# Eighth rows moved with their own chunk, a fifth scale-and-shift on GpSimd, image transfers issued by ScalarE, in a four-layer convolution kernel

## The chip, the cores and the metric

One core of a Trainium2 chip. The metric is device microseconds (us) of one execution of the program, lower is better. In the profile PE is TensorE (PEld its weight loads), DVE is VectorE, ACT is ScalarE, POOL is GpSimd, SP is SyncE, which issues DMAs here.

## What is computed

The input x is (16 images, 16 channels, 384, 384) in f32. Four layers of the same kind follow each other; each one is

```python
def layer(x, W):
    v = group_norm(x, groups=8)                       # no scale, no bias
    mask = (v >= 0)
    att = mask.reshape(b, 16, 3, 128, 3, 128).mean(axis=(3, 5)).reshape(b, 16, 9)
    att = 9 * softmax(att, axis=2) - 1
    att = 1 + sigmoid(att).reshape(b, 16, 3, 3)
    wmod = W[None] * att[:, None]                     # weights of their own for each image
    return x + conv3x3(v, wmod, padding=1)            # per image
```

So a layer needs the mean and variance of a whole image before it can be scaled, and the count of positive values before its weights exist.

## The kernel before

**Layout.** An image is cut into 12 chunks of 32 rows. A chunk holds 4 blocks of 8 rows; partition `16 * row + channel` holds one of the 8 rows of a channel, 4 x 384 values of it per chunk (128 x 1536). Two images are resident in SBUF, one in each buffer p. The kernel works through 64 phases, one per layer and image, with the two images taking turns: phase `8 * pair + q`, q = 0 to 7. A phase handles its image in chunks c = 0 to 11 and, beside it, prepares statistics, weights and first chunks of the other image. Phases q = 1 to 6 are called resident (the next image is already there), q = 7 and q = 0 arriving (the next image is still being loaded).

**A chunk's way.** ACT writes `normed` (scaled and shifted, f32, L319, two buffers) and then `stage` plane 0, the same value in f16 (L329). POOL subtracts the two (L597) into `stage` plane 1, so that both planes together hold the value at high precision. For the chunks in `POOLED`, here 4, 6, 8 and 10, POOL computes `normed` itself (L591). `stage` has 4 slots of one chunk. SP then moves the chunk into `ring`, in which the matmuls find rows in the order in which they need them, also with 4 slots. PE computes three windows of odd rows and three of even rows per chunk, 18 steps of 8 small matmuls, the even ones 8 steps behind the odd ones (L651), and DVE adds the result to the image in two parts (L402).

**The transfers of one chunk.** `move` (L221 to L242) waits for POOL (`low_done`, L224) and for the even windows of the chunk four before it (`even_step`, L226), whose slot it overwrites. Then it issues: rows 0 to 2 (L228), rows 3 to 6 (L229), and row 7, the eighth, which the ring needs one cell further on. That third transfer carries the last cell of the chunk before and three of its own (L231). For the chunk of slot 0 it is two transfers (L233, then L235 or L237) and two more that fill the ring's extra cell at its end (L238, L239), which the even windows of the chunk before need.

**Who waits.** PE starts the odd windows of a chunk when all of its transfers have landed (L719), the even windows when those of the next chunk have (L736), or, for slot 3, when the extra cell is filled (L738). ACT may overwrite a slot of `stage` when the transfers of the chunk three before have landed (L324, L326), since those still read one cell of it, and for slot 3 when the extra cell is filled too (L328).

**The order on the queues is written out.** In its iteration i, SP issues the store of chunk i - 2 (after DVE's write, L209 to L212) and the load of chunk i - 4 (after its store has landed, L216 to L219), in phases q = 6, 7 and 0 alone, and then the move of chunk i + 3. ACT in its iteration i runs squares for the statistics (L312) and normalises chunk i + 4. POOL handles chunk i + 4 too; in a resident phase it makes the new weights at i = 10 just before chunk 2 of the next phase, and copies them to where PE reads them at i = 11 just before chunk 3 (L576 to L584). DVE finishes the attention factors at i = 9 (L455).

Of the kernel before, what the change touches and what calls it, by code (L numbers as in the profile page):

```python
# [13 lines left out]
P = 128  # L14
B, C, H, W = 16, 16, 384, 384
L = 4
KK = 3
BR = P // C
NB = H // BR
CB = 4  # L20
NC = NB // CB
# [33 lines left out]
POOLED = (4, 6, 8, 10)  # L55
# [3 lines left out]
MOVES = (4, 3, 3, 3)  # L59
LAST = 2  # L60
# [35 lines left out]
def build(nc, x_in, dense_in, const_in, zero_in, out):  # L96
    with ExitStack() as ctx:
# [53 lines left out]
        moved = [sem(f"moved{i}") for i in range(SLOTS)]  # L151
        last_moved = sem("last_moved")
# [16 lines left out]
        sp_passed = sem("sp_passed")  # L169
        full_ready = sem("full_ready")  # L170
# [14 lines left out]
        def moved_by(c, k):  # L185

            turn, slot = divmod(c, SLOTS)
            return moved[slot], 16 * MOVES[slot] * TURNS * k + 16 * MOVES[slot] * (turn + 1)

# [14 lines left out]
        def _(sp):  # L204
            def sides(p, c, image, tensor):
                return tensor[bass.ds(image, 1), c, :, :].rearrange("i p x -> (i p) x"), chunk(p, c)

            def store(p, c, pair, k):
                sp.wait_ge(*evacuated(k, c))  # L209
                sp.sem_inc(sp_passed, 1)  # L210
                dram, sram = sides(p, c, 2 * pair + p, out)
                sp.dma_start(dram, sram).then_inc(stored[p][c], 16)  # L212

            def load(p, c, pair, first=False):
                if not first:
                    sp.wait_ge(stored[p][c], 16 * pair)  # L216
                    sp.sem_inc(sp_passed, 1)
                dram, sram = sides(p, c, 2 * pair + p, x_in)
                sp.dma_start(sram, dram).then_inc(loaded[p][c], 16)  # L219

            def move(k, c, first=False):  # L221
                done, slot = moved[c % SLOTS], CB * (c % SLOTS)
                sp.wait_ge(low_done, NC * k + c + 1)
                sp.sem_inc(sp_passed, 1)  # L224
                if not (first and c < SLOTS - 1):
                    sp.wait_ge(even_step, thirds(NW * k + KK * (c - SLOTS) + KK - 1))  # L226
                here = slice(slot, slot + CB)
                sp.dma_start(ring[32:P, 0, here, :], stage[0:48, :, here, :]).then_inc(done, 16)  # L228
                sp.dma_start(ring[:, 1, here, :], stage[48:112, :, here, :]).then_inc(done, 16)  # L229
                if slot:  # L230
                    sp.dma_start(ring[0:32, 0, here, :], stage[112:P, :, slot - 1:slot + CB - 1, :]).then_inc(done, 16)  # L231
                else:
                    sp.dma_start(ring[0:32, 0, 1:CB, :], stage[112:P, :, 0:CB - 1, :]).then_inc(done, 16)  # L233
                    if c == 0:
# [19 lines left out]
            def jobs_of(p, pair, more, ago):  # L254
                jobs = {}
                for c in range(NC):
                    at = c + STORE_AT - NC * ago
                    if 0 <= at < NC:
                        jobs.setdefault(at, []).append(("store", p, c, pair, ago))
# [546 lines left out]
```

## Time and profile before

| | |
|---|---|
| median of 3 runs | 4517.34 us (4513.06 to 4531.16) |
| profiled execution, its own time | 4519.07 us |
| its span, first to last instruction | 4517.3 us |
| granted TensorE clock, mean | 0.946 |
| busy share of the span | PE 77%, DVE 71%, ACT 72%, POOL 68% |
| DMA engines, share of busy time | 72.4% on the one queue of SP |
| SP's transfers | ring: 768 of 386.0 KB, 768 of 289.5, 576 of 96.5, 192 of 72.4, 576 of 24.1; image: 192 loads and 192 stores of 768.0 KB |

In the page's 40 slices the same figure comes back eight times, once per pair of images, with slices of low PE and high DMA share between others of high PE share. A phase begins where DVE starts on chunk 0 (every 24th instruction of L402); the stretches below are cut at such starts. "issue" as releaser means that the engine waited for nothing that the profile shows.

### The profile page before, as it was taken

What the parts mean: (1) busy time and instruction counts of PE and PEld (TensorE: products, weight loads), DVE (VectorE), ACT (ScalarE), POOL (GpSimd) and SP (SyncE); (2) the same over time, 40 slices, a digit from 0 to 9 for tenths busy, and PEclk for the clock granted to TensorE, in tenths of its full rate; (3) what the DMA queues carried; (4) which work ended last, traced back from release to release, by engine and by line L of the source; (5) the groups of instructions that cost most, each with busy time, mean ns of one, the idle gap of its engine ahead of it and who ended that gap; (6) DMA issues with size and microseconds to landing.
All of it is one profiled execution on the core that took longest, in us unless ns stands there. A gap on an engine that the chain in (4) does not pass through costs nothing.

```text
span 4517.3 us, 258705 instructions
## 1 busy us (share of the span) xinstructions
PE 3485.9 (77%) x111208; PEld 1838.6 (41%) x111208; DVE 3202.2 (71%) x5105; ACT 3249.3 (72%) x2390; POOL 3091.1 (68%) x2127
## 2 busy tenths in 40 slices
PE   4788668886778866788668886678866888668886
PEld 2444334443344433444334443344433444334443
DVE  8777577775677756777577775777757777487777
ACT  6888558884588855888558885688856788468875
POOL 4787557875578754788557785588745787457884
PEclk9999899998899988999989998999989999889999
DMA  7566985669856698566985669866697566976667
GB/s 251 142 159 162 307 249 150 160 159 296 254 149 159 158 303 251 146 159 162 310 250 148 165 163 309 242 150 162 174 310 229 149 158 176 308 232 154 162 186 247
DMA packets 316942, 921.39 MB, mean 204 GB/s; under 512 B 52256, under 2 KB 70816, under 8 KB 316704
## 3 DMA queue, kind: packets, MB, share of 16 engines
q1 hardware_dynamic: 316704, 919.40, 72.4%
q14 instruction: 233, 1.91, 0.1%
q8 instruction: 5, 0.08, 0.0%
HBM read 154.75 MB, written 150.99 MB: 68 GB/s over the span
## 4 chain that ended last, share of the span: by engine, by line
PE 39%; issue 21%; SPq 15%; DMA 10%; POOL 6%; DVE 5%; ACT 3%; POOLq 0%; DVEq 0%; ACTq 0%
PE ps L651 37%; DMA ring<-stage 10%; SPq L229 4%; SPq L233 3%; SPq L237 3%; DVE over L440 2%; POOL normed L591 2%; DVE image L402 2%; ACT dump L312 1%; SPq L228 1%; POOL stage L597 1%; SPq L231 1%; SPq L238 1%; POOL weights L584 1%; SPq L219 1%
## 5 line engine op out<-in xcount | busy, mean ns | idle before, releaser
L651 PE MATMUL ps<-ring,weights 64*32 64x512 f16 x110688 | 3407.1, 393 | 870.8 <-DMA ring<-stage 487.8
L597 POOL TENSOR_TENSOR stage<-normed,stage 128x1536 f16<-128x1536 f32 x768 | 2324.8, 3034 | 799.5 <-ACT stage L329 766.0
L651 PEld LDWEIGHTS ps<-ring,weights 64*32 64x32 f16 x110688 | 1758.1, 93 | 2427.3 <-issue 1743.7
L402 DVE SCALAR_TENSOR_TENSOR image<-ps,image 128x1024 f32<-128x1024 f32 (+1 forms) x1536 | 1435.0, 955 | 913.1 <-PE ps L651 898.0
L329 ACT ACTIVATE stage<-image,shift,scale 128x1536 f16<-128x1536 f32 x768 | 1289.7, 1684 | 906.9 <-DMA ring<-stage 885.8
L440 DVE TENSOR_SCALAR_CACHE_REDUCE over<-image,mean 128x2048 uint8<-128x2048 f32 x585 | 1370.9, 2343 | 11.5 <-DVE negmean L427 3.6
L312 ACT ACTIVATE dump<-image,center 128x3072 bf16<-128x3072 f32 x392 | 1111.9, 2837 | 60.6 <-issue 34.8
L319 ACT ACTIVATE normed<-image,shift,scale 128x1536 f32<-128x1536 f32 x512 | 850.9, 1662 | 220.6 <-POOL shift L558 170.9
L591 POOL TENSOR_SCALAR normed<-image,scale,shift 128x1536 f32<-128x1536 f32 x256 | 417.9, 1632 | 36.2 <-issue 36.1
L416 DVE TENSOR_REDUCE sums<-image 128x1 f32<-128x1536 f32 x205 | 351.8, 1746 | 21.5 <-issue 21.4
L584 POOL COPY weights<-wnext 128x128 f16<-128x128 f16 x384 | 106.1, 295 | 176.7 <-PE ps L651 161.1
L556 POOL TENSOR_TENSOR scale<-vareps,const 128x1 f32<-128x1 f32 x65 | 37.3, 574 | 144.5 <-DVE vareps L432 144.5
L402 DVE DVE_READ_ACCUMULATOR image<-ps,image 128x1 f32 x1536 | 127.8, 83 | 0.0
L426 DVE COPY mean<-ps 128x1 f32<-128x1 f32 x65 | 10.3, 158 | 152.4 <-PE ps L669 152.4
L542 POOL TENSOR_SCALAR link<-center,ssum 128x1 f32<-128x1 f32 x65 | 17.4, 268 | 125.7 <-DVE total L411 120.7
L677 PE MATMUL ps<-counts,const 128*128 128x12 f32 x130 | 28.7, 295 | 86.6 <-DVE over L440 86.6
L312 ACT ACTIVATION_READ_ACCUMULATOR dump<-image,center 128x1 f32 x392 | 73.6, 188 | 0.0
L677 PEld LDWEIGHTS ps<-counts,const 128*128 128x128 f32 x130 | 22.5, 216 | 116.5 <-DVE over L440 94.7
L563 POOL TENSOR_SCALAR att<-att 128x12 f32<-128x12 f32 x65 | 13.2, 202 | 76.4 <-DVE att L455 74.5
L445 DVE TENSOR_REDUCE top<-ps 128x1 f32<-128x12 f32 x65 | 11.1, 171 | 73.8 <-PE ps L678 73.8
L432 DVE TENSOR_SCALAR vareps<-ps 128x1 f32<-128x1 f32 x65 | 10.3, 158 | 71.1 <-PE ps L673 71.1
L669 PE MATMUL ps<-ssum,const 128*128 128x1 f32 x130 | 25.2, 263 | 40.1 <-DVE ssum L407 35.4
(38 smaller groups left out, 534.9 us busy)
## 6 DMA issues: line engine op xcount, KB each, us to landing
ring<-stage SPq DMA_DIRECT2D x768, 386.0 KB, 4.3
ring<-stage SPq DMA_DIRECT2D x768, 289.5 KB, 4.0
image<-x_dram SPq DMA_DIRECT2D x192, 768.0 KB, 7.6
out_dram<-image SPq DMA_DIRECT2D x192, 768.0 KB, 7.4
ring<-stage SPq DMA_DIRECT2D x576, 96.5 KB, 4.3
ring<-stage SPq DMA_DIRECT2D x192, 72.4 KB, 4.0
ring<-stage SPq DMA_DIRECT2D x448, 24.1 KB, 2.8
ring<-zero_dram SPq DMA_DIRECT2D x128, 24.1 KB, 2.8
```

Of the source, the lines that this page charges most:

```text
L229: sp.dma_start(ring[:, 1, here, :], stage[48:112, :, here, :]).then_inc(done, 16)
L233: sp.dma_start(ring[0:32, 0, 1:CB, :], stage[112:P, :, 0:CB - 1, :]).then_inc(done, 16)
L312: nc.scalar.activation(dump[:, :], img[p][:, SH * d:SH * (d + 1)], ACT.Square, bias=center[p][:, :], accum_out=squares[p][:, d:d + 1]).the ...
L319: nc.scalar.activation(normed[c % 2][:, :], chunk(p, c), ACT.Identity, bias=shift[p][:, :], scale=scale[p][:, :]).then_inc(normed_act, 1)
L329: nc.scalar.activation(staged(0, c), by_third(chunk(p, c)), ACT.Identity, bias=shift[p][:, :], scale=scale[p][:, :]).then_inc(high_done, 1)
L402: nc.vector.scalar_tensor_tensor(out=rows, in0=ps[:, bank + first:bank + end, :].rearrange("p j x -> p (j x)"), scalar=1.0 / WSCALE, in1=rows,
L416: nc.vector.tensor_reduce(sums[p][:, c:c + 1], chunk(p, c), AX.X, ALU.add).then_inc(fresh_summed, 1)
L440: nc.vector.tensor_scalar(over[:, :].rearrange("p (c x) -> p c x", x=CB * TW), region, mean[:, :], None, ALU.is_ge, ALU.add, accum_out=cou ...
L584: nc.gpsimd.tensor_copy(weights[half][:, :, taps], wnext[:, :, taps]).then_inc(ready, 1)
L591: nc.gpsimd.tensor_scalar(normed[c % 2][:, :], chunk(p, c), scale[p][:, :], shift[p][:, :], ALU.mult, ALU.add).then_inc(normed_pool, 1)
L597: nc.gpsimd.tensor_tensor(staged(1, c), by_third(normed[c % 2][:, :]), staged(0, c), ALU.subtract).then_inc(low_done, 1)
L651: yield nc.tensor.matmul(ps[32 * quad:32 * quad + 32, bank, :].rearrange("p (b w) -> p b w", w=TW), weights[half][HALF * half:HALF * half ...
```

## The change

- `move_edge` carries the eighth rows of a whole chunk, to the cells one further on, as one transfer with a semaphore of its own; for slot 3 this also fills the extra cell, and a second transfer brings the ring's first cell. SP issues it within the move of the next chunk: after the wait for the even windows, before the wait for POOL.
- The two other transfers keep their order. The rest of the extra cell (row 0 of the next chunk's first cell) comes third in the move of the slot-0 chunk.
- PE's odd windows wait for the two main transfers of their chunk; its even windows for the edge transfer of their own chunk and the main ones of the next, for slot 3 for the extra cell's.
- ACT overwrites a slot of `stage` after the main and edge transfers of the chunk four before, for chunks 8 and 0 also after the extra cell's.
- Chunk 2 joins `POOLED`.
- SP no longer issues loads and stores of images, other than the first loads. ACT does, at the start of iteration i: the store of chunk i - 2 after DVE's write, the load of chunk i - 4 after its store has landed.

```diff
-POOLED = (4, 6, 8, 10)
+POOLED = (2, 4, 6, 8, 10)
-MOVES = (4, 3, 3, 3)
-LAST = 2
+MOVES = 2
+EDGES = (1, 1, 1, 2)
+LAST = 1
...
+            def move_edge(c):
+                slot = c % SLOTS
+                done, cell = edge_moved[slot], CB * slot
+                sp.dma_start(ring[0:32, 0, cell + 1:cell + 1 + CB, :], stage[112:P, :, cell:cell + CB, :]).then_inc(done, 16)
+                if c == NC - 1:
+                    sp.dma_start(ring[0:32, 0, 0, :], zero_in).then_inc(done, 16)
+                    sp.dma_start(ring[32:64, 0, CELLS, :], zero_in).then_inc(last_moved, 16)
+                elif slot == SLOTS - 1:
+                    sp.dma_start(ring[0:32, 0, 0, :], stage[112:P, :, CELLS - 1, :]).then_inc(done, 16)
...
             def move(k, c, first=False):
-                done, slot = moved[c % SLOTS], CB * (c % SLOTS)
+                done, cell = moved[c % SLOTS], CB * (c % SLOTS)
+                here = slice(cell, cell + CB)
+                if not (first and c < SLOTS - 1):
+                    sp.wait_ge(even_step, thirds(NW * k + KK * (c - SLOTS) + KK - 1))
+                    sp.sem_inc(sp_passed, 1)
+                if not (first and c == 0):
+                    move_edge((c - 1) % NC)
                 sp.wait_ge(low_done, NC * k + c + 1)
                 sp.sem_inc(sp_passed, 1)
-                if not (first and c < SLOTS - 1):
-                    sp.wait_ge(even_step, thirds(NW * k + KK * (c - SLOTS) + KK - 1))
-                here = slice(slot, slot + CB)
                 sp.dma_start(ring[32:P, 0, here, :], stage[0:48, :, here, :]).then_inc(done, 16)
                 sp.dma_start(ring[:, 1, here, :], stage[48:112, :, here, :]).then_inc(done, 16)
-                if slot:
-                    sp.dma_start(ring[0:32, 0, here, :], stage[112:P, :, slot - 1:slot + CB - 1, :]).then_inc(done, 16)
...
+                if c and not cell:
+                    sp.dma_start(ring[32:64, 0, CELLS, :], stage[0:C, :, 0, :]).then_inc(last_moved, 16)
...
         @block.scalar
+            def store(p, c, own, k):
+                act.wait_ge(*evacuated(k, c))
+                act.sem_inc(act_passed, 1)
+                dram, sram = sides(p, c, 2 * own + p, out)
+                act.dma_start(dram, sram).then_inc(stored[p][c], 16)
+
+            def load(p, c, own):
+                act.wait_ge(stored[p][c], 16 * own)
+                act.sem_inc(act_passed, 1)
+                dram, sram = sides(p, c, 2 * own + p, x_in)
+                act.dma_start(sram, dram).then_inc(loaded[p][c], 16)
...
-                if c >= 3:
-                    act.wait_ge(*moved_by(c - 3, k))
+                if c >= SLOTS:
+                    act.wait_ge(*moved_by(c - SLOTS, k))
+                    act.wait_ge(*edge_moved_by(c - SLOTS, k))
...
-                if c % SLOTS == SLOTS - 1 and not (first and c < SLOTS):
-                    act.wait_ge(last_moved, 16 * LAST * (TURNS * k + c // SLOTS))
+                if c == 2 * SLOTS or c == 0 and not first:
+                    act.wait_ge(last_moved, 16 * LAST * (TURNS * k + c // SLOTS - 1))
...
                 for i in range(NC):
+                    transfer(pair, q, i, more)
...
-                            pe.wait_ge(moved[c], 16 * MOVES[c] * turns + 16 * MOVES[c])
+                            pe.wait_ge(moved[c], 16 * MOVES * turns + 16 * MOVES)
...
                                 if even_window % KK == 0:
-                                    after = even_window // KK + 1
-                                    if 0 < after < SLOTS:
-                                        pe.wait_ge(moved[after], 16 * MOVES[after] * turns + 16 * MOVES[after])
+                                    even_c = even_window // KK
+                                    pe.wait_ge(edge_moved[even_c], 16 * EDGES[even_c] * turns + 16 * EDGES[even_c])
+                                    if even_c < SLOTS - 1:
+                                        pe.wait_ge(moved[even_c + 1], 16 * MOVES * turns + 16 * MOVES)
                                     else:
                                         pe.wait_ge(last_moved, 16 * LAST * turns + 16 * LAST)
```

## Rows read from the trace of the kernel before

**Rows 1.** Busy time by stretch: phase q = 2, 6, 7, 0; last pair's 6, 7.

```profile
core 0: us, PE busy (x) PEld busy (x) DVE busy (x) ACT busy (x) POOL busy (x), PEclk, DMA share, GB/s
...
1334.70:1394.10 59.40, 51.24 (x1752) 28.18 (x1737) 43.99 (x77) 50.05 (x38) 48.19 (x34) 1.00 0.65 163
...
1575.50:1656.60 81.10, 57.68 (x1678) 27.53 (x1668) 48.49 (x77) 43.30 (x33) 50.60 (x34) 0.87 0.91 288
1656.60:1757.80 101.20, 67.41 (x1864) 32.12 (x1848) 59.93 (x85) 53.99 (x41) 44.10 (x32) 0.85 0.95 304
1757.80:1844.10 86.30, 59.03 (x1706) 29.34 (x1714) 65.20 (x91) 59.71 (x44) 54.18 (x36) 0.86 0.57 155
4373.50:4438.10 64.60, 50.09 (x1679) 25.80 (x1677) 48.50 (x78) 42.12 (x31) 48.08 (x33) 1.00 0.87 267
4438.10:4513.50 75.40, 53.84 (x1608) 26.42 (x1591) 59.39 (x85) 34.71 (x28) 32.79 (x22) 0.92 0.73 235
```

**Rows 2.** Waits, phases q = 1 to 5 (1278.1 to 1575.5): us, times, longest.

```profile
ACT stage L329 <- DMA ring<-stage: 45.4, 22, 3.2
...
PE ps L651 <- DMA ring<-stage: 19.7, 13, 3.0
```

**Rows 3.** Line L239 in the same five phases: who waited for it; its landing.

```profile
  PE ps L651: 17.6, 9
...
DMA to landing us min/median/max: 1.9/1.9/2.8
```

**Rows 4.** Timeline of SP at the start of phase q = 2.

```profile
1332.94 0.60 SPq L228 DMA_DIRECT2D ring<-stage  x1
...
1334.23 1.37 SPq L231 DMA_DIRECT2D ring<-stage  x1
1337.76 0.58 SPq L228 DMA_DIRECT2D ring<-stage  x1
...
1340.42 1.43 SPq L237 DMA_DIRECT2D ring<-stage  x1
...
1342.53 0.59 SPq L239 DMA_DIRECT2D ring<-stage  x1
```

**Rows 5.** Timeline of PE over the same boundary.

```profile
1327.17 4.49 PE L651 MATMUL ps<-ring,weights 64*32 64x512 f16 x144 [1.42 <-POOL weights L584]
...
1338.79 4.15 PE L651 MATMUL ps<-ring,weights 64*32 64x512 f16 x144 [0.81 <-DMA ring<-stage]
1344.57 2.40 PE L651 MATMUL ps<-ring,weights 64*32 64x512 f16 x80 [1.62 <-DMA ring<-stage]
```

**Rows 6.** Timeline of POOL over the same boundary, from DVE's last attention step.

```profile
1320.28 0.22 DVE L455 RECIPROCAL att<-att 128x12 f32<-128x12 f32 x1
...
1322.63 3.04 POOL L597 TENSOR_TENSOR stage<-normed,stage 128x1536 f16<-128x1536 f32 x1
1325.61 0.77 POOL L584 COPY weights<-wnext 128x128 f16<-128x128 f16 x3
```

**Rows 7.** Timeline: weights and PE where PE waits for them (end of q = 7).

```profile
1747.23 0.77 POOL L584 COPY weights<-wnext 128x128 f16<-128x128 f16 x3 [0.27 <-POOL wnext L574]
1747.66 10.04 PE L651 MATMUL ps<-ring,weights 64*32 64x512 f16 x288 [5.15 <-POOL weights L584]
```

**Rows 8.** The page's groups of instructions: the scale-and-shift on ACT and on POOL.

```profile
L319 ACT ACTIVATE normed<-image,shift,scale 128x1536 f32<-128x1536 f32 x512 | 850.9, 1662 | 220.6 <-POOL shift L558 170.9
L591 POOL TENSOR_SCALAR normed<-image,scale,shift 128x1536 f32<-128x1536 f32 x256 | 417.9, 1632 | 36.2 <-issue 36.1
```

**Rows 9.** Waits in phase q = 6 (1575.5 to 1656.6).

```profile
PE ps L651 <- DMA ring<-stage: 19.0, 10, 4.8
```

**Rows 10.** Issues in phases q = 6 and 7 (1575.5 to 1757.8): KB, us to landing.

```profile
ring<-stage SPq DMA_DIRECT2D x24, 386.0 KB, 7.3
```

**Rows 11.** Issues in phases q = 1 to 5, same columns.

```profile
ring<-stage SPq DMA_DIRECT2D x60, 386.0 KB, 4.3
```

**Rows 12.** Line L219, the load of a chunk, in phases q = 6 and 7.

```profile
L219 SPq DMA_DIRECT2D image<-x_dram x22: 351/1224/2844, 1593.9 to 1755.6; - x22
```

More of the change, by code:

```diff
@@ L204, in _, with load @@
         def _(sp):
[L205 to L216, printed above, removed]
+            def load(p, c):
+                sp.dma_start(chunk(p, c), x_in[p, c, :, :]).then_inc(loaded[p][c], 16)
@@ L254, in jobs_of @@
[L254 to L259, printed above, removed]
-                    at = c + LOAD_AT - NC * ago
-                    if more and 0 <= at < NC:
-                        jobs.setdefault(at, []).append(("load", p, c, pair + 1, ago))
-                return jobs
-            def both(a, b):
-                return {i: a.get(i, []) + b.get(i, []) for i in range(NC)}
@@ L268, in later, with phase @@
-            def later(pair, more):
-                for q in range(1, CYCLE - 2):
-                    phase(CYCLE * pair + q, {})
-                phase(CYCLE * pair + 6, jobs_of(0, pair, more, 0))
+                if c and not cell:
+                    sp.dma_start(ring[32:64, 0, CELLS, :], stage[0:C, :, 0, :]).then_inc(last_moved, 16)
+            def phase(k, first=False, more=True):
+                for i in range(NC):
+                    ahead = i + MOVE_AHEAD
+                    if ahead < NC or more:
+                        move(k + ahead // NC, ahead % NC, first and ahead < NC)
+                    elif ahead == NC:
+                        sp.wait_ge(even_step, thirds(NW * (PHASES - 1) + KK * (NC - SLOTS) + KK - 1))
+                        move_edge(NC - 1)
@@ L280, in _ @@
                 move(0, c, True)
[L281 to L283 removed]
+            phase(0, first=True)
             with sp.Fori(0, B // 2 - 1) as pair:
[L285 to L296 removed]
+                for q in range(1, CYCLE + 1):
+                    phase(CYCLE * pair + q)
+            for q in range(1, CYCLE):
+                phase(CYCLE * (B // 2 - 1) + q, more=q < CYCLE - 1)
             for p in range(2):
@@ L303, in _, with sides, transfer @@
         def _(act):
+            def sides(p, c, image, tensor):
+                return tensor[bass.ds(image, 1), c, :, :].rearrange("i p x -> (i p) x"), chunk(p, c)
+            def store(p, c, own, k):
[8 more added lines that the diff above has]
+                act.dma_start(sram, dram).then_inc(loaded[p][c], 16)
+            def transfer(pair, q, i, more):
+                for p, own, ago in {6: ((0, pair, 0),), 7: ((0, pair, 1), (1, pair, 0)), 0: ((1, pair - 1, 1),)}.get(q, ()):
+                    c = i - STORE_AT + NC * ago
+                    if 0 <= c < NC and not (isinstance(own, int) and own < 0):
+                        store(p, c, own, CYCLE * pair + q - ago)
+                    c = i - LOAD_AT + NC * ago
+                    if more and 0 <= c < NC and not (isinstance(own, int) and own < 0):
+                        load(p, c, own + 1)
             def square(p, d, n, life, *sources):
```

57 lines of the change are left out of this document (16 added, 41 removed).

## The prediction

> **What bounds the kernel now.** I cut the trace at the starts of phases and read busy time, clock and DMA share of each stretch first. There are two regimes. In a resident phase (q = 2, 59.4 us) PE is busy for 51.2 us at the full clock of 2.4 GHz, ACT for 50.1, POOL for 48.2, and the DMA engines are 0.65 busy [rows 1]. In phases q = 6 and 7, with the images' transfers, the phase takes 81.1 and 101.2 us, the DMA engines are 0.91 and 0.95 busy, and the mean granted clock is 0.87 and 0.85, so PE, which waits often, spends a part of them at 1.2 GHz. Phase q = 0 (86.3 us) has a DMA share of 0.57 and a DVE that is busy for 65.2 us: it is held by statistics of the new image, not by transfers.
>
> Next I asked who ended PE's waits. In the five phases q = 1 to 5, which take 1575.5 - 1278.1 = 297.4 us, PE waits 19.7 us for `ring` transfers, and ACT 45.4 us for the same [rows 2]. One line holds nearly all of PE's part: L239, the last piece of the ring's extra cell, with 17.6 us in 9 waits, though it lands 1.9 us after its issue [rows 3]. The timeline of SP says why. The move of chunk 4 begins at 1337.76 and L239 comes fifth, at 1342.53, behind L231 and its like, which hold the queue for 1.37 to 1.43 us each where L228 holds it for 0.60 [rows 4]. PE stops 1.62 us for it and resumes at 1344.57; shortly before, it had waited 0.81 us for the third transfer of chunk 3 [rows 5]. So the resident phases are paced by PE plus an avoidable order on SP's queue. In phases 6 and 7 the DMA engines themselves are nearly full, and the queue is only where this shows.
>
> **Part 1: the edge transfer.** Each resident phase has two slot-0 chunks inside it, and PE meets both. In the new order the slot-0 move issues L228, L229 and then the extra cell's piece: it starts 1.2 us after the move instead of 4.8. The edge pair of the chunk before (1.37 + 1.43 us of queue) goes ahead of the wait for POOL. At 1337.76 SP had been free since 1334.23 + 1.37 = 1335.60, so 2.2 of these 2.8 us fall into time in which SP waited anyway. The piece then lands near 1337.8 + 0.6 + 1.2 + 1.9 = 1341.5, against PE's wish at 1344.57 - 1.62 = 1342.95. Where SP waits for PE's even windows instead, all 2.8 us come after that wait: 2.8 + 1.2 + 1.9 = 5.9 us, and two chunks of PE's work (2 x 51.2 / 12 = 8.5 us) cover it. The even windows no longer wait for a third transfer of the next chunk, which is 0.6 us of queue earlier; that takes most of the 0.81. Of 19.7 us I take 16.7 away and leave 0.6 per phase, since DVE's writes are the next thing late. The deeper use of `stage` removes most of ACT's 45.4 us of waits. I count nothing for it, since what hides it is PE's own pace; it matters because POOL's next chunks come earlier and keep part 1 true.
>
> **Part 2: the fifth scale-and-shift.** ACT gives up 64 x 1.66 us, POOL takes 64 x 1.63 [rows 8]. Neither sets the pace: POOL would be busy 48.2 + 1.6 = 49.8 of a phase that I expect near 56.5, ACT 48.4. But chunk 2 stands at one sharp place. At the boundary POOL gets DVE's attention factors at 1320.28 + 0.22, makes weights, does chunk 2's subtraction (1322.63) and only then copies the weights at 1325.61 [rows 6]. PE had stopped at 1327.17 - 1.42 = 1325.75. The wait bears POOL's name, but the first of three copies ended at about 1325.61 + 0.26 = 1325.87, and PE resumed 1.30 us later. Where PE truly waits for weights it resumes at 1747.66, 0.17 us after the first copy's end [rows 7]. So some 1.1 us of this stop belong to PE's own loop and hide a late copy. The new operation plus a short handover puts the copies 1.8 us later, 0.7 us more than is hidden. This occurs at 5 boundaries of a pair (into q = 2 to 6; elsewhere POOL makes weights after the subtractions or PE comes later): +3.5 us. POOL's chunk 3 waits for PE's even windows before it and is not later against PE.
>
> Resident phases together: -16.7 + 3.5 = -13.2 us per pair, times 8 = **-106 us**. Bounds: all 19.7 gone and no late copy, -158; nothing gone and 1.8 us at each boundary, +72.
>
> **Part 3: images on ACT's queue.** SP loses 384 issues in all and three waits' worth of order. ACT gains them: 24 loads and 24 stores per pair. A load holds SP for 1.22 us at the median [rows 12]. In phase 7 ACT is busy for 54.0 of 101.2 us, so 24 such issues even at 1.22 us (29 us) lie in idle time; if ACT were full they would cost all of it. The store's wait for DVE at ACT's iteration i concerns chunk i - 2, six behind the one that ACT is about to scale, and only four chunks fit in `stage`, so it seldom comes last. What can be won is bounded by the DMA engines: at the same rate, fully busy, phase 6 would need 0.91 x 81.1 = 73.8 us and phase 7 0.95 x 101.2 = 96.1, which is -7.3 and -5.1. A main transfer lands after 7.3 us there and 4.3 in resident phases [rows 10, 11], and PE waits 19.0 us for the ring in phase 6 [rows 9]: there is demand to fill the gaps. I take this and 0.6 us in phase 0: -13 us, times the 7 pairs with loads = -91. The last pair stores only (64.6 and 75.4 us): -5. Together **-96 us**. Bounds: -42 per pair, if these phases fell to the last pair's 64.6 and 75.4; and above, a loss if ACT is held up (below).
>
> Which engine's queue helps is unknown from this trace, as it has one queue only. The Trainium skill's page "DMA: Bandwidth & Descriptors" ("Issuing engines are not separate DMA queues") says that all issuers share the same 16 DMA engines and that a second one saves issue time alone; by it part 3 would bring close to nothing. The same page ("Queues, rings and completion order") says that a DMA engine takes turns between queues packet by packet; by it ring transfers would no longer stand behind whole image transfers. No run so far tells between them.
>
> **The sum** is made against the profiled execution's 4519.1 us, 1.7 us above the median of the runs: 4519 - 106 - 96 = **4317 us**. About 0.5% (23 us) is what a measurement of this kernel can tell from no change.
>
> **Rivals.**
> - **Image phases do not move** (one pool of DMA engines, already 0.91 to 0.95 busy). For it: the shares. Against: PE's waits and the low clock there. Only part 1 and 2 remain: 4519 - 106 = 4413 us.
> - **Ring transfers overtake images.** Phases 6 and 7 then approach the last pair, whose image traffic is half: if they get two thirds of the way, (16.5 + 25.8) x 2/3 = 28 us per pair, 4519 - 106 - 7 x 28 - 5 = 4212 us. Against: the share leaves room for more bytes only if the engines get more efficient, and these would be lent from the image's arrival, which the next phase needs.
> - **The waits only change their name.** PE's ring waits turn into waits for DVE or POOL at the same places, and images stay: 4510 us, no change. For it: four engines are busy 44 to 51 of 59.4 us. Against: 8 us of every resident phase are idle on PE.
> - **Slower: ACT is held up by transfers.** Its place is ACT's iteration in phases 6 and 7: 54.0 / 12 = 4.5 us of work against a pace of 101.2 / 12 = 8.4. It decides when issues and waits for landed stores exceed 3.9 us per iteration. With two issues at the longest of L219, 2.84 us [rows 12], an iteration takes 10.2 us, 1.8 too long, 24 times per pair, 7 pairs: 302 us. Half of it is absorbed by the lead that ACT has; 4519 - 106 + 151 = 4564 us. Against: most issues are short, and a landed store is waited for two iterations after its issue.
>
> **How the numbers follow.** Forecast 0.50, image phases unmoved 0.17, ring overtakes 0.15, same 0.08, slower 0.10. The first three are faster by over 0.5%: 0.82. The range holds forecast, 4413 and 4212, which is 0.82 of the chance: 4205 to 4440, the margins taking in a resident part between half and all of the 19.7 us.
>
> **What the profile after would show.** Resident phases near 56.5 us; PE's ring wait there under 5 us per pair and none for the extra cell; PE's stop at the weights 2.1 us instead of 1.42, resumed 0.15 us after the first copy. POOL's count of scale-and-shifts 320, ACT's 448. Two DMA queues, phases 6 and 7 at a DMA share of 0.97 or more and 75 and 96 us long. I am wrong if resident phases stay above 58.5 us (another engine sets their pace), if ring landings in phases 6 and 7 rise above 9 us with PE waiting longer (images crowd the ring out), or if ACT shows long idle times before L329 that end with DVE or a landed store.

## The result and the profile after

| | before | after |
|---|---|---|
| median of 4 runs each | 4517.37 us | 4453.49 us (4431.85 to 4471.68) |
| ratio after / before, 95% interval | | 0.9852 [0.9803, 0.9900] |
| profiled execution, its span | 4519.07, 4517.3 | 4431.85, 4430.0 |
| granted TensorE clock, mean | 0.946 | 0.936 |

The change is faster by 1.5%, 64 us, where 200 were forecast (4317, range 4205 to 4440). The sign is right, and the size lies outside the range. The profiled execution is the lowest of its four runs, 21.6 us under their median, so the trace shows the change at its best.

The same four phases of the same pair as in [rows 1], q = 2, 6, 7 and 0, in the same columns:

```profile
1309.60:1367.10 57.50, 51.23 (x1752) 27.22 (x1739) 43.88 (x79) 48.41 (x37) 49.45 (x35) 1.00 0.71 167
1542.10:1621.20 79.10, 55.03 (x1678) 26.84 (x1673) 48.52 (x77) 40.63 (x30) 48.75 (x34) 0.91 1.00 318
1621.20:1717.80 96.60, 63.68 (x1769) 30.91 (x1761) 60.04 (x86) 51.66 (x39) 49.51 (x35) 0.86 0.91 301
1717.80:1801.90 84.10, 58.32 (x1811) 29.50 (x1803) 65.07 (x91) 58.85 (x43) 54.30 (x37) 0.88 0.61 157
```

The resident phase is 1.9 us shorter (2.9 were expected). Phases 6 and 7 are 2.0 and 4.6 us shorter, where 6 and 5 were expected, and that in the fastest run. In the resident phase PE and DVE are busy as long as before (51.2 and 43.9 us), so its gain is idle time. In phase 6 PE is busy 2.7 us less with as many matmuls, at a granted clock of 0.91 against 0.87; that is this pair, and over the whole execution PE is busy 3499.4 us, before 3485.9.

PE's waits in q = 1 to 5 (1252.4 to 1542.1, 289.7 us against 297.4), to be held against [rows 2]; then POOL's timeline and PE's at the boundary of [rows 5, 6]:

```profile
PE ps L652 <- POOL weights L585: 10.9, 6, 2.1
...
PE ps L674 <- POOL svar L553: 4.9, 4, 1.3
PE ps L652 <- DMA ring<-stage: 4.9, 9, 1.0
```

```profile
1295.46 1.63 POOL L592 TENSOR_SCALAR normed<-image,scale,shift 128x1536 f32<-128x1536 f32 x1
1297.25 3.03 POOL L598 TENSOR_TENSOR stage<-normed,stage 128x1536 f16<-128x1536 f32 x1 [0.16 <-POOL normed L592]
1300.21 0.76 POOL L585 COPY weights<-wnext 128x128 f16<-128x128 f16 x3
```

```profile
1300.65 5.93 PE L652 MATMUL ps<-ring,weights 64*32 64x512 f16 x144 [2.13 <-POOL weights L585]
1313.27 4.16 PE L652 MATMUL ps<-ring,weights 64*32 64x512 f16 x144 [0.37 <-DMA ring<-stage]
1317.80 2.40 PE L652 MATMUL ps<-ring,weights 64*32 64x512 f16 x80 [0.37 <-DMA ring<-stage]
```

The ring wait went from 19.7 to 4.9 us. The stop of 1.62 us at the slot-0 chunk is now 0.37. In its place the stop at the weights grew from 1.42 to 2.13 us: the new operation stands right before the subtraction and the copies. The timeline of SP at the start of q = 2 shows the new order of a slot-0 move, against [rows 4]: the edge pair of the chunk before (L220, L225), two main transfers, and the piece for the extra cell (L241) third, 1.3 us after the first main one.

```profile
1309.02 1.18 SPq L220 DMA_DIRECT2D ring<-stage  x1
1310.60 1.11 SPq L225 DMA_DIRECT2D ring<-stage  x1
1312.37 0.61 SPq L238 DMA_DIRECT2D ring<-stage  x1
1313.04 0.60 SPq L239 DMA_DIRECT2D ring<-stage  x1
1313.68 1.38 SPq L241 DMA_DIRECT2D ring<-stage  x1
```

So far this is the prediction's picture. The issues in phases q = 6 and 7 (1542.1 to 1717.8; the last number is the median from issue to landing) are not. PE's wait there follows them:

```profile
out_dram<-image ACTq DMA_DIRECT2D x24, 768.0 KB, 8.4
image<-x_dram ACTq DMA_DIRECT2D x23, 768.0 KB, 11.7
ring<-stage SPq DMA_DIRECT2D x24, 386.0 KB, 10.8
ring<-stage SPq DMA_DIRECT2D x24, 289.5 KB, 8.6
```

```profile
PE ps L652 <- DMA ring<-stage: 39.1, 15, 4.5
```

A main ring transfer lands after 10.8 us where [rows 10] has 7.3. PE's wait for the ring over both phases is 39.1 us; the same query on the kernel before gave:

```profile
PE ps L651 <- DMA ring<-stage: 34.7, 18, 4.8
```

The landing is one half of the sign that the prediction named for "images crowd the ring out". The other half, a longer wait of PE, shows in this pair but not in the mean: over the six middle pairs PE waits 40.4 us a pair for the ring in these two phases, against 39.6 before. (The kernel before still had its slow edge order; held against the new order without ACT's queue, below, the wait is longer.)

### The profile page after: what moved, and what is told of

Same layout as the page of the kernel before. It is cut to its first block, busy times and chain, and to the rows that moved or that the text cites. A ratio compares the mean times of both kernels' runs of the same rounds, so it can differ in the third digit from the quotient of the medians.

```text
span 4430.0 us, 260040 instructions
## 1 busy us (share of the span) xinstructions
PE 3499.4 (79%) x111208; PEld 1802.4 (41%) x111208; DVE 3198.7 (72%) x5105; ACT 3154.6 (71%) x2326; POOL 3187.7 (72%) x2191
## 4 chain that ended last, share of the span: by engine, by line
PE 40%; issue 18%; DMA 15%; DVE 11%; POOL 10%; SPq 5%; ACT 1%; DVEq 0%; POOLq 0%; ACTq 0%
PE ps L652 38%; DMA ring<-stage 14%; POOL stage L598 5%; DVE over L441 5%; DVE image L403 4%; SPq L238 2%; POOL normed L592 1%; SPq L239 1%; SPq L220 1%; DVE sums L417 1%; SPq L225 1%; PE ps L678 0%; PE ps L670 0%; POOL weights L585 0%; DMA ring<-zero_dram 0%
## 5 line engine op out<-in xcount | busy, mean ns | idle before, releaser
L652 PEld LDWEIGHTS ps<-ring,weights 64*32 64x32 f16 x110688 | 1723.7, 94 | 2382.6 <-issue 1663.2
L313 ACT ACTIVATE normed<-image,shift,scale 128x1536 f32<-128x1536 f32 x448 | 746.6, 1667 | 744.4 <-POOL stage L598 376.6
L592 POOL TENSOR_SCALAR normed<-image,scale,shift 128x1536 f32<-128x1536 f32 x320 | 520.9, 1628 | 16.8 <-issue 16.7
L330 ACT ACTIVATE att<-att 128x12 f32<-128x12 f32 x65 | 13.8, 212 | 70.6 <-DVE att L448 69.5
L674 PE MATMUL ps<-svar,const 128*128 128x1 f32 x130 | 26.5, 273 | 44.4 <-POOL svar L553 44.4
## 6 DMA issues: line engine op xcount, KB each, us to landing
ring<-stage SPq DMA_DIRECT2D x256, 24.1 KB, 3.9
ring<-zero_dram SPq DMA_DIRECT2D x128, 24.1 KB, 2.3
```

The costliest lines, as they stand in the source:

```text
L313: nc.scalar.activation(normed[c % 2][:, :], chunk(p, c), ACT.Identity, bias=shift[p][:, :], scale=scale[p][:, :]).then_inc(normed_act, 1)
L592: nc.gpsimd.tensor_scalar(normed[c % 2][:, :], chunk(p, c), scale[p][:, :], shift[p][:, :], ALU.mult, ALU.add).then_inc(normed_pool, 1)
L652: yield nc.tensor.matmul(ps[32 * quad:32 * quad + 32, bank, :].rearrange("p (b w) -> p b w", w=TW), weights[half][HALF * half:HALF * half ...
```

## The experiments

Each comparison is with runs of the kernel before on the same chip, in us, with a 95% interval of the ratio. "Pair" means the lengths of eight phases in a profiled execution, averaged over pairs 1 to 6 (counted from 0).

### The three parts one by one

**e1_edge_only**: the edge transfers, the waits of PE and the deeper use of `stage`; images stay with SP, four pooled chunks.

```diff
 # the kernel after, with the kernel before's:
+POOLED = (4, 6, 8, 10)
+store, load, jobs_of: on SP, in the order of before
```

> The edge transfers and their waits alone; four scale-and-shifts on POOL, images on SP's queue. Theory A (each part acts by itself, edge transfers are the gain and the fifth scale-and-shift takes some of it back): resident phases lose the 3.3 us of ring waits that the changed kernel lost, with no late weights and no wait for the variance, so near 56.5 us, and the image phases stay: -13 us per pair, 4519 - 8 x 13 = about 4410 us, faster than the changed kernel (4453). Theory B (the parts lean on each other: the edge order needs the relieved ACT and the relieved SP queue): resident phases no better than 58 us and a time of 4455 or more.

**e2_actq_only**: the kernel before with its images' loads and stores issued by ACT.

```diff
-SP:  store(p, c, pair, k - ago); load(p, c, pair)
+ACT: transfer(pair, q, i, more)
```

> The kernel before with images on ACT's queue alone. Theory A: image phases go as in the changed kernel (-6 us per pair, ring landings up from 7.3 to 9 us or more), resident phases unchanged at 59.5: 4519 - 7 x 6 = about 4477 us. Theory B (ring transfers crowded out are a loss by themselves, which the edge order hides): image phases longer than before, 4520 us or more.

**e3_pool5_only**: the kernel before with a fifth pooled chunk.

```diff
-POOLED = (4, 6, 8, 10)
+POOLED = (2, 4, 6, 8, 10)
```

> The kernel before with chunk 2's scale-and-shift on POOL alone. Theory A: the weights come 1.8 us later, 0.7 us of it uncovered, and POOL's variance is later: +0.7 to +1.5 us at 5 boundaries per pair, 4545 to 4580 us. Theory B: ACT is the engine that needs relief, so that this alone is a gain: under 4510 us.

**e4_edge_actq**: the kernel after without the fifth pooled chunk.

```diff
-POOLED = (2, 4, 6, 8, 10)
+POOLED = (4, 6, 8, 10)
```

> The changed kernel without the fifth scale-and-shift. Theory A: PE's stop at the weights back to 1.42 us, its wait for the variance back under 0.8: 1.2 us less at 5 boundaries in 8 pairs, -48 us, about 4405 us. Theory B: ACT with chunk 2 and the image transfers is too full: no faster than the changed kernel, 4450 us or more.

| | median | ratio |
|---|---|---|
| before, same chip | 4521.95 | |
| e1_edge_only | 4356.32 | 0.9639 [0.9614, 0.9663] |
| e2_actq_only | 4567.41 | 1.0105 [1.0086, 1.0124] |
| e3_pool5_only | 4570.92 | 1.0107 [1.0090, 1.0124] |
| e4_edge_actq | 4416.94 | 0.9778 [0.9759, 0.9797] |

One part gains and two lose. The edge transfers alone are worth 166 us, more than the whole change. The images on ACT's queue cost 45 us alone and 61 on top of the edges, so they lose with the old edge order as well as with the new one. The fifth scale-and-shift costs 49 alone, and 0.9852 against 0.9778 (0.0074, or 33 us) in the change.

Phases q = 6 and 7 of e1, then of e4 (pair as above, columns as above):

```profile
1513.90:1590.00 76.10, 57.98 (x1675) 27.31 (x1658) 48.38 (x77) 43.76 (x33) 48.18 (x34) 0.87 0.96 309
1590.00:1683.40 93.40, 63.81 (x1824) 30.55 (x1816) 59.93 (x85) 51.58 (x38) 46.30 (x32) 0.87 0.97 328
```

```profile
1531.10:1610.30 79.20, 56.97 (x1678) 27.25 (x1663) 48.34 (x78) 41.03 (x31) 46.81 (x33) 0.87 0.99 314
1610.30:1709.10 98.80, 61.59 (x1744) 30.05 (x1736) 60.09 (x87) 52.46 (x39) 47.66 (x33) 0.88 0.90 297
```

With SP issuing everything, the DMA engines are already 0.96 and 0.97 busy: most of the gaps that Part 3 wanted to fill with a second queue were filled by the edge order. The issues in the same two phases of e1, then of e4, and PE's wait for the ring in each:

```profile
ring<-stage SPq DMA_DIRECT2D x24, 386.0 KB, 7.3
ring<-stage SPq DMA_DIRECT2D x24, 289.5 KB, 6.6
...
PE ps L668 <- DMA ring<-stage: 27.5, 16, 4.5
```

```profile
ring<-stage SPq DMA_DIRECT2D x24, 386.0 KB, 11.2
ring<-stage SPq DMA_DIRECT2D x24, 289.5 KB, 8.9
...
PE ps L652 <- DMA ring<-stage: 41.2, 14, 5.3
```

Averaged over pairs, phases 6, 7 and 0 are 3.0, 2.9 and 3.6 us longer in e4 than in e1, and the resident ones are the same. The pair shown is the one in which e1's PE waits least: over the six middle pairs its wait for the ring in phases 6 and 7 is 34.7 us a pair in e1 and 42.7 in e4. Over the whole profiled execution it is 341.6 and 418.6 us. PE is also busy 33.8 us longer in e4 (3491.4 against 3457.6) with as many matmuls, at a mean granted clock of 0.938 against 0.952.

In e2, over the kernel before, the main transfers kept their 7.3 us; what landed later there were the small pieces for the ring's ends, 8.4 us for 24.1 KB against 3.1. PE's wait for the ring over the whole execution is the same (489.3 us, before 487.8). What grew is PE's busy time, by 35.7 us with as many matmuls (mean clock 0.924, before 0.946), and its wait for weights (182.1 us, before 148.9). So late ring transfers are not the whole account of what ACT's queue costs. e2's phase 6 is 0.98 busy; its phase 7, in the same columns, is less busy than the 0.95 of before:

```profile
1669.10:1768.50 99.40, 59.55 (x1616) 27.76 (x1608) 55.54 (x81) 48.30 (x36) 42.89 (x32) 0.78 0.86 274
```

The traces show a second thing. In phase 7 of e4 the DMA share is 0.90 and not 0.97, because for a while no engine has work. ACT's timeline there, and then one stretch of it in the columns of [rows 1]:

```profile
1656.12 2.07 ACTq L286 DMA_DIRECT2D image<-x_dram  x1
1673.90 1.68 ACT L313 ACTIVATE normed<-image,shift,scale 128x1536 f32<-128x1536 f32 x1 [21.68 <-POOL shift L559]
1674.45 0.34 ACTq L280 DMA_DIRECT2D out_dram<-image  x1
1675.04 0.36 ACTq L286 DMA_DIRECT2D image<-x_dram  x1
```

```profile
1669.60:1675.30 5.70, 4.77 (x146) 2.37 (x146) 5.63 (x10) 1.40 (x1) 2.28 (x3) 1.00 0.00 1
```

ACT waits 21.7 us for `shift`, the statistics of the next image, before it can scale that image's first chunk, and the image transfers of its next iteration stand behind this wait. In the kernel's order ACT handles chunk i + 4 in iteration i and SP moves chunk i + 3, so ACT meets the next image one iteration earlier than SP does; SP would have issued one more store and load first. The store of 1674.45 had been ready since DVE's write ended at 1670.90, and the load of 1675.04 since its chunk's earlier store landed at 1658.30. From 1669.60 to 1675.30 the DMA share is 0.00.

| | e1 | e6 | e9 | e4 | e12 | e13 |
|---|---|---|---|---|---|---|
| images on ACT's queue | none | loads | stores | both | both | both |
| time over e1, by ratios, us | | none | 19 | 63 | 59 | 61 |
| all DMA engines idle in phase 7, us a pair | 0.1 | 0.5 | 2.2 | 6.1 | 6.0 | 7.2 |

(e6, e9, e12 and e13 follow below; the last row is the mean over pairs 1 to 6 in the profiled execution, and it is 0.4 in the kernel before, 8.7 in e2 and 4.6 in the kernel after.) Idle engines and cost go together over the runs of the table; e2, on the old edge order, idles more than e4 and loses less (45 us). Seven pairs of 6 us would be 42 of the 61 us, an estimate from e4's row, if each idle us were a lost one. That is not shown: in e4 ACT's wait for `shift` is itself longer than in e1 (19.4 to 23.8 us a pair against 13.6 to 15.2), as PE comes later to the matrix product that it needs. No run issues the images from ACT ahead of this wait.

For the fifth scale-and-shift, phases q = 2 and 4 of the fourth pair, e3 and then the kernel before:

```profile
1914.00:1975.70 61.70, 52.70 (x1752) 29.20 (x1743) 44.00 (x77) 48.93 (x37) 50.13 (x35) 0.97 0.63 157
...
2037.30:2098.80 61.50, 52.56 (x1752) 28.26 (x1746) 44.00 (x77) 48.55 (x37) 49.77 (x35) 0.97 0.62 157
```

```profile
1900.60:1960.20 59.60, 51.36 (x1752) 28.40 (x1751) 44.09 (x79) 50.16 (x38) 48.27 (x34) 1.00 0.65 162
...
2020.00:2079.80 59.80, 52.70 (x1752) 28.11 (x1751) 44.02 (x77) 50.34 (x38) 48.37 (x34) 0.97 0.65 162
```

The phases are 1.7 to 2.1 us longer, and PE is busy 1.3 us longer with the same number of matmuls wherever the granted clock is 0.97, that is, where a part of the phase ran at 1.2 GHz instead of 2.4. Of the 30 resident phases q = 1 to 5 in the six middle pairs, 19 have such a piece in e3, 5 in the kernel before, 8 in e2, 11 in the kernel after, and none in e1 and e4. Each of these pieces begins within 1.3 us of the end of a stop of PE of 1.95 to 3.0 us. For e3 (phase q = 2) and then for the kernel before (phase q = 4), the stop and the clock behind it:

```profile
1966.81 5.92 PE L651 MATMUL ps<-ring,weights 64*32 64x512 f16 x144 [2.11 <-POOL weights L584]
...
1967.50:1970.90 3.40, 3.40 (x72) 1.64 (x65) 2.01 (x5) 2.23 (x3) 1.27 (x4) 0.50 0.85 210
```

```profile
2029.94 6.36 PE L651 MATMUL ps<-ring,weights 64*32 64x512 f16 x160 [1.95 <-DMA ring<-stage]
...
2030.70:2034.10 3.40, 3.40 (x79) 1.42 (x63) 1.78 (x2) 0.83 (x1) 2.51 (x2) 0.50 0.83 206
```

In e3 17 of the 19 pieces stand at the stop for weights (2.1 us), in the kernel after all 11. In the kernel before and in e2 they stand at stops for the ring, and none at the 1.4 us stop for weights. In e1 and e4 no stop of PE in these phases is longer than 1.5 us. Not every long stop has a piece behind it: 17 of 30 weights stops in e3 do, and 11 of 30 in the kernel after. So a late copy costs twice: its 0.7 us, and in many phases 1.3 us of slower matmuls.

### Which side of ACT's queue costs

Two theories were open. In one, ACT itself is held up, by the waits that precede each transfer or by the issues. In the other, two queues share the DMA engines in another way than one, to the ring's cost. A third, which these runs were not made for, is the reverse of the first: the transfers are held up by ACT, as its timeline above shows.

**e5_ghost_waits** (on e1): ACT executes all the waits for its transfers, but SP issues them.

```diff
+ACT, in transfer(pair, q, i, more), at the start of iteration i:
+                act.wait_ge(*evacuated(k, c))
+                act.wait_ge(stored[p][c], 16 * own)
```

> Edge transfers alone, images issued by SP, but ACT also executes each wait that the change gives it (DVE's write of chunk i - 2, the landed store of chunk i - 4) without issuing anything. Theory A (images on a second queue crowd the ring out, ACT's order costs nothing): as edge transfers alone, 0.964 of before, about 4356 us. Theory B (ACT, held in order by those waits, supplies the ring late): as edge transfers with images on ACT, 0.978 of before, about 4417 us.

**e6_loads_on_act** (on e1): loads from ACT, stores from SP. **e9_stores_on_act** (on e1): the reverse.

```diff
+e6: ACT: load(p, c, own + 1)                     SP: store
+e9: ACT: store(p, c, own, CYCLE * pair + q - ago)    SP: load
```

> Edge transfers alone, only the loads issued by ACT, the stores by SP. Theory A: half of the image traffic is taken out of the ring's line, so about half of the 61 us are lost: 4375 to 4400 us, ring landings in phases 6 and 7 between 7 and 9 us. Theory B: the wait for a landed store is the worse of the two on ACT, so nearly all of it: 4405 us or more.

> Edge transfers alone, only the stores issued by ACT, the loads by SP; the counterpart of loads on ACT (0.962). Theory A (the loss comes when all image transfers have left the ring's line, whichever they are): no loss here either, 4340 to 4365 us, ratio near 0.963. Theory B (it is the stores on ACT's queue that cost): 4400 us or more, ratio near 0.977.

| | median | ratio | before |
|---|---|---|---|
| e5_ghost_waits | 4353.33 | 0.9629 [0.9613, 0.9646] | 4523.45 |
| e6_loads_on_act | 4348.84 | 0.9618 [0.9602, 0.9634] | 4523.45 |
| e9_stores_on_act | 4375.66 | 0.9682 [0.9653, 0.9712] | 4515.95 |

ACT's execution of the waits costs nothing. This clears ACT's own work, but not the third theory, as SP issues the transfers in e5. Loads alone on ACT cost nothing either (the main ring transfers land after 8.5 us). Stores alone cost 0.0043, some 19 us, beside e1 in another group of runs, which is just over the noise of the two ratios; both together cost 61. In e9 the main transfers land after 8.7 us, hardly later than in e6, so the landing does not tell a case that costs from one that doesn't. PE's ring wait over the whole execution does order them: 341.6 us in e1, 356.8 in e6, 369.9 in e9, 418.6 in e4.

**e10_small_act** (on e4) and **e11_small_sp** (on e1): all image transfers but the first loads carry a sixteenth of the columns. Issues and waits are all there, the traffic isn't. Both leave out the rest of each image, so they compute on other values; each was run twice.

```diff
-                dram, sram = sides(p, c, 2 * own + p, out)
+                dram, sram = (side[:, 0:CH // 16] for side in sides(p, c, 2 * own + p, out))
```

> Edge transfers with images on ACT, but each later load and store carries a sixteenth of the chunk's columns (the rest of the images is not moved), so that issues and waits stay and the traffic goes. Theory A (the loss is contention between the transfers): equal to the same cut with images on SP, within 10 us. Theory B (the loss is ACT's time for issuing): 30 to 60 us slower than that.

> Edge transfers alone, images on SP, each later load and store cut to a sixteenth of the columns (the rest of the images is not moved). All theories: the image phases without image traffic, phase 6 near 58 us and phase 7 near 72: about 4356 - 7 x (18 + 20) = 4090 us. The pair with the run before it tells what the queue costs without traffic.

Measured: 4030.57 us, 0.8920 [0.8887, 0.8954] with ACT's queue; 4107.63, 0.9091 [0.9057, 0.9125] with SP's. Phases q = 6 and 7 of e10, then of e11:

```profile
1428.00:1485.80 57.80, 50.71 (x1687) 27.05 (x1680) 47.83 (x78) 41.88 (x31) 46.95 (x33) 0.97 0.77 184
1485.80:1560.70 74.90, 55.36 (x1736) 28.62 (x1728) 59.54 (x87) 52.78 (x40) 48.01 (x34) 0.89 0.62 148
```

```profile
1449.00:1509.30 60.30, 49.32 (x1678) 25.14 (x1662) 47.95 (x77) 42.09 (x31) 47.64 (x33) 1.00 0.73 167
1509.30:1592.10 82.80, 57.52 (x1752) 28.45 (x1744) 59.57 (x85) 54.43 (x42) 47.77 (x34) 0.90 0.62 141
```

This is the sharpest pair. Without the bytes, ACT's queue is 77 us faster than SP's, mostly in phase 7; with them it is 61 slower. Issuing from ACT relieves SP as Part 3 said, and the issues do not hold ACT up. The loss needs the bytes: it lies in how the transfers share the DMA engines, or in how late ACT issues them when there is much to move; this pair of runs doesn't tell which. Between e1 and e11, phases 6 and 7 shrink by 15.8 and 10.6 us in the pair shown (15.7 and 13.1 over the six middle pairs): that is what the traffic costs there.

### How the transfers share the engines

**e7_quarters** (on e4): each image transfer as four of a quarter of the columns, so that its rows are 1536 bytes long and not 6144.

```diff
-                act.dma_start(dram, sram).then_inc(stored[p][c], 16)
+                for x in range(0, CH, CH // 4):
+                    act.dma_start(dram[:, x:x + CH // 4], sram[:, x:x + CH // 4]).then_inc(stored[p][c], 16)
```

> Edge transfers with images on ACT, each image transfer cut into four of a quarter of the columns, so packets of 1536 bytes instead of 6144 beside the ring's 3088. Theory A, if the DMA engines take turns packet by packet: the ring's share grows, its landings in phases 6 and 7 fall from 9 and 11 us to 8 or less, and the time falls below 4417, to about 4385 us. Theory B: four times the issues on ACT and more packets, no gain: 4425 us or more.

Measured: 4566.03 us, 1.0093 [1.0075, 1.0111]. Phases q = 6 and 7, then issues over both:

```profile
1568.90:1657.20 88.30, 58.36 (x1678) 28.05 (x1668) 47.74 (x77) 35.86 (x27) 45.26 (x32) 0.83 0.95 277
1657.20:1770.50 113.30, 63.17 (x1752) 30.05 (x1744) 59.97 (x86) 58.12 (x42) 49.47 (x35) 0.77 0.90 263
```

```profile
ring<-stage SPq DMA_DIRECT2D x24, 386.0 KB, 7.3
ring<-stage SPq DMA_DIRECT2D x24, 289.5 KB, 5.6
```

Ring transfers land as fast as in e1 again (7.3 and 5.6 us), so the rows of the other queue's transfers bear on how long they take. But the busy engines moved 277 and 263 GB/s instead of 314 and 297, in 33378 packets over both phases instead of 14240, and ACT had four times the issues. The phases grew by 9 and 14.5 us. The landing came as the theory of shares has it; the time did not.

**e12_late_act** (on e4) starts stores and loads one iteration later, **e13_spaced_act** (on e4) issues the load at the end of ACT's iteration instead of right behind the store.

```diff
-STORE_AT, LOAD_AT = 2, 4
+e12: STORE_AT, LOAD_AT = 3, 5
+e13: transfer(pair, q, i, more, "store") first, transfer(pair, q, i, more, "load") last in iteration i
```

> Edge transfers with images on ACT, store and load of a chunk one iteration later (chunks i - 3 and i - 5). Theory A (on a queue of their own the image transfers come too early and take bandwidth from the ring): a part of the 61 us comes back, 4380 to 4400 us. Theory B (what counts is the share of the DMA engines while both queues are full, not the moment): 4417 us or more, since the new image also arrives later.

> Edge transfers with images on ACT, but ACT issues the load at the end of its iteration, not right behind the store, so that two image transfers stand less often together in its queue. Theory A (the ring transfers lose their turns while image transfers are always in line beside them): ring landings fall under those of images on ACT (9 and 11 us) and a part of the 61 us returns, 4380 to 4405 us. Theory B (spacing does not matter while the DMA engines are full anyway): 4410 us or more.

Measured: 4411.44 us, 0.9769 [0.9740, 0.9798], and 4413.01 us, 0.9773 [0.9747, 0.9799]. Both are e4's 0.9778 within their intervals. Neither a later start nor two issues apart brings anything back. The main ring transfers still land after 10 to 12 us, and the engines still stand idle in phase 7, for 6.0 and 7.2 us a pair: both edits leave ACT's transfers behind its wait for `shift`.

### What the fifth scale-and-shift costs by its place

**e14_pool_chunk1** (on e1): the fifth pooled chunk is 1, whose place in POOL's order is before the work at the boundary.

```diff
-POOLED = (4, 6, 8, 10)
+POOLED = (1, 4, 6, 8, 10)
```

> Edge transfers alone, with a fifth scale-and-shift on POOL, but of chunk 1 instead of chunk 2. Theory A (the fifth one costs by its place between the making and the copying of the weights): PE's stop there stays at 1.4 us and the time near 4356 us, at most 4365. Theory B (it costs by POOL's load): 4385 us or more, as chunk 2's did.

Measured: 4351.77 us, 0.9643 [0.9626, 0.9659], against e1's 0.9639: nothing. PE's stops at the weights in q = 1 to 5 are at most 1.4 us again. POOL can do five chunks; chunk 2 is the wrong one. But it brings nothing either, as ACT does not set the pace.

### A faster version

**e8_early_variance** (on e1): in resident phases POOL computes the next image's variance one chunk earlier, since PE waits at its matrix product (L690 in e1).

```diff
-                    if i == plan.pool:
+                    if i == plan.pool - plan.resident:
                         variance(o, n)
+                    if i == plan.pool:
                         make_scale(o, n)
```

> Edge transfers alone, and in resident phases POOL computes the variance one chunk earlier (before chunk 7's subtraction instead of chunk 8's), the scale at its old place. Theory A (PE waits 1.2 us per phase for the variance because POOL stands in its order): that wait goes, 1.2 us in 4 to 5 phases of 8 pairs, -40 us: about 4316 us. Theory B (the time goes to the next wait, DVE's writes): within 10 us of 4356.

**e15_loads_act_early_var**: e8's edit on e6.

> Edge transfers, loads issued by ACT and stores by SP, variance one chunk earlier: the parts that gained, together. If they add (0.9618 and 0.9603 against 0.9639 of edge transfers alone): 0.958, about 4333 us. If the variance's gain was the same stop of PE that the loads' relief takes: 4340 to 4350 us.

Measured: 4340.52, 0.9603 [0.9586, 0.9621], and 4339.95, 0.9605 [0.9577, 0.9633]. PE's waits over the whole run, e1 and then e8:

```profile
PE ps L668 <- DMA ring<-stage: 341.6, 229, 4.8
PE ps L690 <- POOL svar L569: 46.0, 39, 5.2
```

```profile
PE ps L669 <- DMA ring<-stage: 371.5, 239, 5.1
PE ps L691 <- POOL svar L569: 5.2, 1, 5.2
```

The wait for the variance is gone (46.0 to 5.2 us), and 30 of those 41 us came back as waits for the ring. Whether the two edits add is not settled: the interval of the second run, 0.9577 to 0.9633, holds both 0.958 (they do) and 0.9603 (they don't). Both versions are ahead of the kernel after by 2.5%, and of e1 by some 15 us, which is at the edge of their intervals.

## Why the prediction was right or wrong

By ratios, the change is -0.0361 (edges) + 0.0139 (images on ACT) + 0.0074 (fifth scale-and-shift) = -0.0148, or about -163 + 63 + 33 us. The prediction had -134 for the edges, -96 for the images and +28 for the copy.

- **Part 1, the edge transfer: right in mechanism, and too small in total.** The long wait for the extra cell is gone, and the ring wait of q = 1 to 5 fell by 14.8 us for 16.7 expected (e1: 19.7 to 6.2). ACT's wait for the ring fell from 45.4 to 2.7 us there. But an emptier wait list is not a shorter phase by as much: in e1 phases 1 to 5 are 12.1 us shorter per pair, since PE's waits for POOL's variance grew from 2.5 to 5.1 us. What made the total larger lies outside the resident phases, where the prediction had put this part at nothing: 6, 7 and 0 lost 5.2, 4.4 and 1.7 us per pair. That is 11.3 of the 13 us that the prediction had given to ACT's queue. Gaps in the DMA engines' work came from SP's order of ring transfers, not from SP's issuing of images.
- **Part 2, the copy of the weights: right in place and size, incomplete in price.** The stop is 2.13 us, for 2.1 expected; the first copy ends at about 1300.21 + 0.76 / 3 = 1300.46, and PE resumes at 1300.65, 0.19 later (0.15 expected). The step missed that a stop of that length often has a piece at 1.2 GHz behind it. That is why e3 costs 49 us and not 28; in the change it is 33, with an interval of some 20 us around it. That ACT gains nothing from 64 operations less was right (e14).
- **Part 3, the images on ACT's queue: this is the step that failed.** "There is demand to fill the gaps" read the DMA share of the kernel before, 0.91 and 0.95, as room that a second queue would turn into shorter phases. The term was -96 us; it measured +45 us with that room still there (e2) and +61 with most of it already taken by Part 1 (e4; e1's shares are 0.96 and 0.97). So there were two errors. The smaller one is in the sum: two parts were each given the same gaps. The larger one is that the queue does not give what it was expected to give even where the gaps are its own. In e2 phase 6 is filled (0.98) and is no shorter for it (82.5 us by the mean over pairs, before 81.7); in phase 7 the share falls to 0.86, as all engines stand idle for a while. What the second queue did instead, on top of the edges: main ring transfers land after 11.2 us and not 7.3, PE waits 418.6 us for the ring and not 341.6, and the engines stand idle for 6.1 us in each phase 7 and not 0.1. The gain by free issue slots exists (e10 against e11, -77 us) where the traffic does not. (SP loses 360 issues by this part and not 384, as the first 24 loads stay with it.)

**The rivals.** "Image phases do not move", 4413 us, was the rival nearest to the change's 4453.49 and to e4's 4416.94, but by another sum: -166 + 61. "Ring transfers overtake images" had the sign of the sharing wrong: they were overtaken. "ACT is held up" by issues and waits fell by e5 and e10, and its 151 us were too much; a loss from this part was right, at 45 to 61 us. The prediction named the crowding only as a sign of being wrong, without a chance of its own, and transfers that wait behind ACT's work not at all. The Trainium skill's page "DMA: Bandwidth & Descriptors", in "Issuing engines are not separate DMA queues", says that issuers share the 16 DMA engines, so that a second one saves issue time alone; e10 and e11 agree on the saved issue time, and e4 against e1 shows that beyond it there can be a loss. In "Queues, rings and completion order" the same page has an engine take turns between queues packet by packet. That fits e7, where shorter rows on the other queue brought the ring's landing back to 7.3 us: with rows of 6144 bytes on one queue and of 3088 on the other, equal turns would be unequal shares. No trace here shows the turns.

**What stays open.** How the 61 us divide between ring transfers that land later and transfers that stand behind ACT's wait for `shift` is not settled. The idle engines go with the cost over e6, e9 and e4, and the late landings do so only in part, but one feeds the other: a late ring transfer makes PE late, PE makes `shift` late, and that holds ACT. The run that would tell is one with ACT's image transfers a place earlier, ahead of that wait. It was not tried with three queues either, nor with the ring's transfers on ACT and the images on SP.

## What to carry to other kernels

When two parts of a change lay claim to the same idle resource, here the last 5 to 9% of the DMA engines, sum them once: cost the second part on the profile that the first one leaves. And ask first whether a part can have the idle share at all: the second queue alone lost 45 us. It takes the issuing off a busy sequencer, but it changes two things. Bulk transfers no longer stand in line with the urgent ones, so check the landing times of the urgent ones before and after. And they now stand in the program order of the engine that issues them: look for its longest wait, here 21.7 us for statistics, and ask which transfers are behind it. Last, place added work by the handover it stands before, not by how busy its engine is: the same operation cost 33 to 49 us before the weights' copy and nothing one chunk earlier.

## What the runs showed of the hardware

- With images (768 KB, rows of 6144 bytes) on a second queue beside the ring's, ring transfers of 386 KB landed after 11.2 us and not 7.3 (e4, e1), while the DMA share went from 0.96 to 0.99 in phase 6 and from 0.97 to 0.90 in phase 7. With rows of 1536 bytes there they were back at 7.3 us, at 277 and 263 GB/s in place of 314 and 297 (e7).
- Every piece at 1.2 GHz in the resident phases began within 1.3 us of the end of a PE stop of 1.95 to 3.0 us. Behind the weights' stop of 2.1 us it was there in 17 of 30 phases in e3 and 11 of 30 in the kernel after, behind the one of 1.4 us in none of 30 in e1, e4 and the kernel before.
- The duration of an issue on SP is not fixed: the edge transfer L220 took 0.585 us at least and 4.05 at most in the kernel after, with a median of 0.595.
